# Narrow attention: row scores of single heads in a ring of three PSUM banks, raw and turned outputs in one bank, the first heads' terms transferred first

## The edit

- Row scores of each of the two heads have a bank of their own, out of a ring of three (banks 0, 1 and 6); the maxima are taken by one reduction for each head. The ring also hands out the bank for a batch's turned rows and for its projection.
- Raw and turned outputs share bank 7, one half each; the values of a quad wait until the quad before has been divided.
- The transfer that spreads the terms is issued as first group (four heads), for keys and queries, then the other three groups; steps 0 and 1 wait for the first group alone.
- The zero padding of the terms is written to DRAM during memory attention, not at the start of this block.

```diff
+    def save_padding(self, sp):
+        sp.wait_ge(self.zero_ready, 1)
+        for j in range(2):
+            for half in range(2):
+                sp.dma_start(self.saved[j, half][:, 3 * NK:, :], self.zero[:]).then_inc(self.pad_saved, 16)
...
-        o_bank, turn_bank = bank[6], bank[7]
+        o_cols, turn_cols = bank[7][:, 0:SEQ], bank[7][:, SEQ:]
+        row_banks = [bank[0], bank[1], bank[6]]
...
-        ring = []
+        ring = [("rows", i) for i in range(2 * 2)]
         for n in range(END):
-            if n % 2 == 0 and 0 <= (n - 4) // 2 < QUADS:
-                ring.append(("quad", (n - 4) // 2))
+            if n + 2 < STEPS:
+                ring += [("rows", 2 * (n + 2) + h) for h in range(2)]
...
         def wait_free(engine, what):
-            at = ring.index(what)
-            if at >= 1:
-                kind, i = ring[at - 1]
+            s = at_ring[what]
+            if s >= 3:
+                kind, i = ring[s - 3]
                 engine.wait_ge(freed[kind][0], freed[kind][1](i))
...
+                if half == 0:
+                    sp.wait_ge(given.pad_saved, 16 * 4)
+                spread = lambda j, some: sp.dma_start(
+                    op[j][half][:, some, :], saved[j, half].rearrange("(g i) s n -> (i s) g n", g=GROUPS)[:, some, :])
                 for j in (1, 0):
-                    sp.wait_ge(parts_saved[j][half], 16 * 4)
-                    sp.dma_start(op[j][half][:], saved[j, half].rearrange("(g i) s n -> (i s) g n", g=GROUPS))\
-                        .then_inc(terms_ready[half], 16)
+                    sp.wait_ge(parts_saved[j][half], 16 * 3)
+                    spread(j, slice(0, 1)).then_inc(first_terms_ready[half], 16)
+                for j in (1, 0):
+                    spread(j, slice(1, GROUPS)).then_inc(terms_ready[half], 16)
...
             def row_scores(n):
                 b, c, hp = place(n)
-                if n >= 1:
-                    pe.wait_ge(max_ready, n)
-                if n in (0, STEPS // 2):
+                if n % (STEPS // 2) == 0:
+                    pe.wait_ge(first_terms_ready[half_of(b)], 16 * 2)
+                if n % (STEPS // 2) == 2:
                     pe.wait_ge(terms_ready[half_of(b)], 16 * 2)
                 queries, keys, at = op[0][half_of(b)], op[1][half_of(b)], tokens(b)
+                for h in range(2):
+                    wait_free(pe, ("rows", 2 * n + h))
...
-                        ins = nc.tensor.matmul(rows_pair[:, h, qt * SEQ:(qt + 1) * SEQ],
+                        ins = nc.tensor.matmul(ring_bank(("rows", 2 * n + h))[:, qt * SEQ:(qt + 1) * SEQ],
...
             def values(u):
...
                 else:
-                    pe.wait_ge(oc_ready, u)
+                    pe.wait_ge(on_ready, u)
...
             def turn_quad(u):
-                wait_free(pe, ("quad", u))
...
             def maxima(n):
...
-                nc.vector.tensor_reduce(max_col[n % 2][:], rows_pair.rearrange("p h (q n) -> p h q n", q=QT), AX.X, ALU.max,
-                                        negate=True).then_inc(max_ready, 1)
+                for h in range(2):
+                    nc.vector.tensor_reduce(max_col[n % 2][:, h, :], ring_bank(("rows", 2 * n + h)).rearrange("p (q n) -> p q n", q=QT),
+                                            AX.X, ALU.max, negate=True).then_inc(max_ready, 1)
```

More of the change, by code:

```diff
@@ L658, in _ @@
             g.narrow.load(sp)
+            g.narrow.save_padding(sp)
         @block.gpsimd
         def _(pool):
+            nc.gpsimd.memset(g.narrow.zero[:], 0.0).then_inc(g.narrow.zero_ready, 1)
             nc.gpsimd.memset(v_hi[:, :, :, DK], 1.0).then_inc(v_ones, 1)
@@ L2093, in __init__ @@
         ]
+        self.saved = nc.dram_tensor("narrow_parts", [2, 2, NHEADS, 32, BANK], F16, kind="Internal").ap()
+        self.zero = ctx.enter_context(nc.sbuf_tensor("narrow_zero", [P, BANK], F16))
+        self.zero_ready, self.pad_saved = (nc.alloc_semaphore(name=f"narrow_{n}") for n in ("zero_ready", "pad_saved"))
+    def save_padding(self, sp):
[3 more added lines that the diff above has]
+                sp.dma_start(self.saved[j, half][:, 3 * NK:, :], self.zero[:]).then_inc(self.pad_saved, 16)
 def narrow_attention(nc, g, a):
@@ L2107, in narrow_attention @@
         TERMS = 3 * NK
-        saved = nc.dram_tensor("narrow_parts", [2, 2, NHEADS, 32, BANK], F16, kind="Internal").ap()
+        saved = given.saved
         parts = [[r.sb(f"n{name}_parts{half}", [P, 2, BANK], F16) for half in range(2)] for name in "qk"]
@@ L2115, in narrow_attention @@
         diag = [r.sb(f"n_max_diag{i}", [P, 2, QT, P], F16) for i in range(3)]
-        zero = r.sb("n_zero", [P, BANK], F16)
         ident_h, ones_h = r.sb("n_identity_h", [P, P], F16), r.sb("n_ones_h", [P, P], F16)
@@ L2123, in narrow_attention @@
         nb = NormBuffers(r, "narrow_norm")
-        x_biased, zero_ready, consts_ready, v_ones, xt_psum = (r.sem(n) for n in (
-            "x_biased", "zero_ready", "consts_ready", "v_ones", "xt_psum"))
+        x_biased, consts_ready, v_ones, xt_psum = (r.sem(n) for n in ("x_biased", "consts_ready", "v_ones", "xt_psum"))
         xt_ready = [r.sem(f"xt_ready{half}") for half in range(2)]
@@ L2131, in narrow_attention @@
         terms_ready = [r.sem(f"terms_ready{half}") for half in range(2)]
+        first_terms_ready = [r.sem(f"first_terms_ready{half}") for half in range(2)]
         rows_done, max_ready, diag_ready, scored, exp_ready, pv_done = (r.sem(n) for n in (
@@ L2137, in narrow_attention @@
         bank = [g.psum[:, i, :] for i in range(8)]
-        rows_pair, q_pair, k_pair, v_pair = (g.psum[:, i:i + 2, :] for i in (0, 2, 4, 6))
+        q_pair, k_pair, v_pair = (g.psum[:, i:i + 2, :] for i in (2, 4, 6))
         score_pair = [q_pair, k_pair]
-        o_bank, turn_bank = bank[6], bank[7]
+        o_cols, turn_cols = bank[7][:, 0:SEQ], bank[7][:, SEQ:]
+        row_banks = [bank[0], bank[1], bank[6]]
         place = lambda n: (n // 2 // GROUPS, n // 2 % GROUPS, n % 2)
@@ L2158, in narrow_attention @@
                 ring.append(("out", output_after[n]))
-        freed = {"quad": (on_ready, lambda i: i + 1), "turn": (ont_ready, lambda i: i + 1),
+        at_ring = {what: s for s, what in enumerate(ring)}
+        freed = {"rows": (max_ready, lambda i: i + 1), "turn": (ont_ready, lambda i: i + 1),
                  "out": (y_ready, lambda i: QT * (i + 1))}
+        ring_bank = lambda what: row_banks[at_ring[what] % 3]
         block = ctx.enter_context(nc.Block())
         def wait_free(engine, what):
-            at = ring.index(what)
-            if at >= 1:
-                kind, i = ring[at - 1]
+            s = at_ring[what]
+            if s >= 3:
+                kind, i = ring[s - 3]
                 engine.wait_ge(freed[kind][0], freed[kind][1](i))
@@ L2170, in _ @@
         def _(sp):
[L2171 to L2174, removed]
             for half in range(2):
@@ L2188, in _ @@
         def _(pool):
-            nc.gpsimd.memset(zero[:], 0.0).then_inc(zero_ready, 1)
             nc.gpsimd.memset(v_heads[:, :, :, NK], 1.0).then_inc(v_ones, 1)
@@ L2199, in spread_maxima @@
             def spread_maxima(n):
-                pool.wait_ge(max_ready, n + 1)
+                pool.wait_ge(max_ready, 2 * n + 2)
                 if n >= 3:
@@ L2226, in row_scores @@
                 b, c, hp = place(n)
-                if n >= 1:
-                    pe.wait_ge(max_ready, n)
-                if n in (0, STEPS // 2):
+                if n % (STEPS // 2) == 0:
+                    pe.wait_ge(first_terms_ready[half_of(b)], 16 * 2)
+                if n % (STEPS // 2) == 2:
                     pe.wait_ge(terms_ready[half_of(b)], 16 * 2)
                 queries, keys, at = op[0][half_of(b)], op[1][half_of(b)], tokens(b)
+                for h in range(2):
+                    wait_free(pe, ("rows", 2 * n + h))
+                if n == 1:
+                    pe.wait_ge(v_ready, 2)
                 for qt in range(QT):
@@ L2274, in values @@
                         head = ((2 * b + kt) * NHEADS + GH * c + j) * NW
-                        ins = nc.tensor.matmul(o_bank[32 * j:32 * (j + 1), 0:SEQ], v[:, head:head + 32],
+                        ins = nc.tensor.matmul(o_cols[32 * j:32 * (j + 1), :], v[:, head:head + 32],
                                                e[(2 * u + j // 2) % 4][:, j % 2, kt, :], start=(kt == 0), stop=(kt == 1))
@@ L2279, in turn_quad @@
             def turn_quad(u):
-                wait_free(pe, ("quad", u))
-                if u == 0:
-                    pe.wait_ge(v_ready, 2)
                 pe.wait_ge(oc_ready, u + 1)
                 for qt in range(QT):
-                    ins = nc.tensor.transpose(turn_bank[:, qt * P:(qt + 1) * P], oc[u % 2][:, qt * P:(qt + 1) * P], g.ident[:])
+                    ins = nc.tensor.transpose(turn_cols[:, qt * P:(qt + 1) * P], oc[u % 2][:, qt * P:(qt + 1) * P], g.ident[:])
                 ins.then_inc(oc_turned, 1)
@@ L2291, in turn_out @@
```

(12 more changed lines are left out.)

## The computation

```python
query = _split_heads(q @ Wq + bq)          # 4 x 16 heads x 256 x 8
key_ = _split_heads(k @ Wk + bk)
value = _split_heads(v @ Wv + bv)
logits = jnp.einsum('bhqd,bhkd->bhqk', query, key_) / jnp.sqrt(jnp.asarray(DEPTH, query.dtype))
attn = jax.nn.softmax(logits, axis=-1)
out = jnp.einsum('bhqk,bhkd->bhqd', attn, value)
B, H, S, d = out.shape
concat = out.transpose(0, 2, 1, 3).reshape(B, S, H * d)
return concat @ Wo + bo
# around it
x = _layernorm(x + _L1_xattn_ref(x, ctx_1024, ctx_1024, ...), axis=-1)
```

## The kernel as it stood

| | before |
|---|---|
| median of 3 runs | 861.3 us |
| profiled execution, its own time | 860.42 us |
| its span | 858.6 us |
| granted TensorE clock, mean (1 is full) | 0.869 |
| TensorE busy | 655.4 us (76%) |
| VectorE busy | 581.3 us (68%) |
| ScalarE busy | 439.6 us (51%) |
| GpSimd busy | 343.7 us (40%) |

### Profiler output for the unedited kernel

The page is one execution under the profiler, slowest core; times in us unless marked ns, Lnnn a source line. Parts: engine busy times, 40 slices in busy tenths (PEclk is TensorE's granted clock), DMA queues, the critical chain, the costliest instruction groups (busy, mean ns, idle before and its releaser), DMA issues. The chain is left out here.

```text
span 858.6 us, 19301 instructions
## 1 busy us (share of the span) xinstructions
PE 655.4 (76%) x7876; PEld 473.9 (55%) x7876; DVE 581.3 (68%) x1186; ACT 439.6 (51%) x680; POOL 343.7 (40%) x315
## 2 busy tenths in 40 slices
PE   7996799999998405892779798979798835988442
PEld 2332477777787204561557697847697822444232
DVE  3896677786865684327769769369877464676686
ACT  5662688686875102121469663468853422555143
POOL 6695396565555520000649700039810012443000
PEclk9899899999999755696689899989999966899685
DMA  6464200000000000000000000000000006000000
GB/s 231 181 224 128 53 2 3 3 3 2 3 3 3 6 0 1 9 11 0 0 2 2 2 2 2 3 0 2 2 2 2 2 24 196 2 2 1 1 0 24
DMA packets 20405, 24.44 MB, mean 28 GB/s; under 512 B 4232, under 2 KB 16720, under 8 KB 20320
## 3 DMA queue, kind: packets, MB, share of 16 engines
q1 hardware_dynamic: 19888, 23.22, 8.3%
q10 hardware_dynamic: 432, 0.01, 0.0%
HBM read 20.54 MB, written 2.69 MB: 27 GB/s over the span
## 5 line engine op out<-in xcount | busy, mean ns | idle before, releaser
L672 POOL TENSOR_TENSOR probs_lo<-probs,probs_hi 128x768 f16<-128x768 f32 x64 | 105.1, 1644 | 69.4 <-ACT probs L862 62.1
L919 DVE TENSOR_REDUCE max_cols<-banks 128x2 f16<-128x768 f32 x64 | 61.6, 962 | 19.9 <-PE banks L749 19.7
L861 ACT ACTIVATE probs_hi<-banks 128x768 f16<-128x768 f32 x64 | 51.8, 810 | 25.5 <-PE banks L771 25.1
L2336 ACT ACTIVATE n_probs<-banks 128x1024 f32<-128x1024 f32 x32 | 32.7, 1023 | 39.5 <-PE banks L2259 39.4
L2376 DVE TENSOR_REDUCE n_max_cols<-banks 128x4 f32<-128x1024 f32 x32 | 39.1, 1221 | 20.4 <-PE banks L2235 19.1
L2204 POOL TENSOR_TENSOR n_max_diag<-n_identity_h,n_max_cols 128x512 f16<-128x512 f16 x32 | 33.2, 1039 | 46.5 <-DVE n_max_cols L2376 46.5
L862 ACT ACTIVATE probs<-banks 128x768 f32<-128x768 f32 x64 | 51.5, 805 | 0.0
L1503 POOL TENSOR_TENSOR g_diag_products<-g_probs,identity_two 128x512 f32<-128x512 f32 x32 | 40.6, 1270 | 21.1 <-ACT g_probs L1817 13.0
L790 PE MATMUL banks<-values_hi,probs_hi 128*128 128x65 f16 x384 | 42.2, 195 | 6.7 <-DVE out_normal L936 3.8
L1496 POOL TENSOR_TENSOR g_values_lo<-g_values,g_values_hi 128x512 f16<-128x512 f32 x16 | 18.0, 1124 | 68.1 <-DVE g_values L1931 68.1
L1612 PE MATMUL banks<-g_values_hi,g_probs_cols_hi 128*128 128x65 f16 (+1 forms) x384 | 41.8, 199 | 2.8 <-DVE g_probs_cols_lo L1942 2.2
(11 more groups left out here) (484 smaller groups left out, 2192.9 us busy)
## 6 DMA issues: line engine op xcount, KB each, us to landing
c_wide<-ssm_c_rows SPq DMA_DIRECT2D x8, 512.0 KB, 3.9
abs_z<-ssm_c_rows SPq DMA_DIRECT2D x4, 512.0 KB, 4.3
soft_tail<-ssm_c_rows SPq DMA_DIRECT2D x4, 512.0 KB, 4.4
nk_terms<-narrow_parts SPq DMA_DIRECT2D x2, 512.0 KB, 3.9
nq_terms<-narrow_parts SPq DMA_DIRECT2D x2, 512.0 KB, 4.7
narrow_parts<-nk_parts SPq DMA_DIRECT2D x6, 128.0 KB, 3.5
narrow_parts<-nq_parts SPq DMA_DIRECT2D x6, 128.0 KB, 3.1
x_rows<-in_x_dram SPq DMA_DIRECT2D x1, 512.0 KB, 4.4
```

What stands on the lines that cost most here:

```text
L672: nc.gpsimd.tensor_tensor(flat(e_lo[n % 3][:]), flat(e[n % 2][:]), flat(e_hi[n % 3][:]), ALU.subtract)\
L861: nc.scalar.activation(e_hi[n % 3][:], banks_of(("unit", n))[:, :, 0:KEYS], ACT.Exp, scale=DK ** -0.5)
L919: nc.vector.tensor_reduce(max_col[n % 2][:].rearrange("p (h n) -> p h n", h=2)[:, :, 0], row_banks[:, :, 0:KEYS], AX.X, ALU.max, negate=Tr ...
```

## Expected

Two waits were taken to bound narrow attention: for the terms and first maxima at the start, and for each step's reduction in the loop. 861.3 - 3 - 4 gave about 854 us; expected 854.0, 848 to 859 in 8 of 10 cases.

## Timing with the edit

The edit saved 0.94% of the run time.

The changed kernel took 853.58 us (median of 6 runs, 852.78 to 855.79) against 861.93 us before; the ratio is 0.9906, 95% interval 0.9879 to 0.9933, so 5.8 to 10.4 us less. The span of the profiled execution fell from 858.6 to 851.6 us, by 7.0. Narrow attention, from its first transposes to the first instruction of its layer norm on VectorE, took 93.72 us before (703.49 to 797.21) and 87.23 us after (703.06 to 790.29). That is 6.49 us of the 7.0; the block began 0.43 us earlier, which is less than its start moved between two executions of the changed kernel (703.06 and 702.16 us).

A forecast was written before the change was run, and what follows sets the result against it.

The forecast's parts named there:

- start: Start of narrow attention: step 2's row scores come at about 720.3 us instead of 723.49, 3 us gained.
- loop: Loop of narrow attention: TensorE's waits for the reduction of the step before cost 5.6 us, of which 4 go away.
- tail: End of narrow attention, behind the last row scores: said to stay as it was.
- The sum of the prediction: Whole kernel: 861.3 less 3 at the start and 4 in the loop, about 854 us.
- The rest about when everything landed before: Start of narrow attention: terms after the first groups land near 720 us, about when all landed before.
- the way to a slower kernel: Loop: VectorE becomes the pace and adds 6 us while the start gains nothing visible, about 865 us.
- The padding: Zero padding of the terms: it lay in idle time of the queue, so moving it brings nothing.

## Afterwards

### Why the prediction was right

**The main cause.** Two waits of TensorE in narrow attention became shorter, and each alone is worth about 4.6 us, shown by kernels that had one part of the change each: the loop with three banks for row scores, with all terms transferred at once, measured 0.9946 of the time before (0.9920 to 0.9972), the early transfer of the first four heads' terms in the old loop 0.9946 (0.9921 to 0.9972), both together 0.9906 (0.9879 to 0.9933). Inside the block the sum by the traces is 3.8 (start) + 4.6 (loop) - 1.3 (clock) - 0.6 (tail) = 6.5 us, of 7.0 by which the profiled span fell.

The sum of the prediction, 854.0 us, met the 853.58 us in part by luck. The two mechanisms were right, but start and loop gained 1.4 us more than was counted, and clock and tail, which the sum left out, took 1.9 us away.

**The start was said to gain 3 us, and gained 3.8.** The prediction let the first groups land 2 us sooner and step 2 follow at 720.3 us. They landed 3.2 us sooner by the clock of the block, 2.1 us after their issue where the large transfer took 5.3, and steps 0 and 1 were done before the rest of the terms came, so step 2 started at 719.29 us, when the terms were there. "The rest about when everything landed before" held: 16.23 us after the start of the block, against 16.14.

**The loop was said to regain 4 of 5.6 us of waiting for maxima, and gained 4.6.** From the row scores of step 9 to those of step 31, at full clock in both traces, 11 pairs of steps shrank from 45.63 us (739.25 to 784.88) to 41.04 (736.34 to 777.38), 0.42 us each. TensorE's idle time before row scores fell from 5.6 to 1.2 us. The reason is the third bank: with a ring of only two, everything else as changed, TensorE waited again (0.50 us for the maxima of an ordinary step, 0.61 for the copy of a batch's turned rows), ordinary pairs took 3.96 us instead of 3.39, and the kernel took 866.0 us, 1.0031 of the time before. Without the third bank the half-size reductions gained nothing: the pairs were longer than the 3.80 us before. Sharing a bank between raw and turned outputs is of use because it frees the third one; it was not run alone.

**VectorE was named as the way to a slower kernel.** The prediction counted 1.4 us a step for two reductions instead of 1.22 for one, 6 us over the loop. Each took 682 ns, close to the 0.7 counted, but the two of a step overlap a little: 30 steps kept VectorE busy for 38.4 us instead of 36.6, only 1.8 us more, and it still waited 10.5 us for TensorE. With only two banks, where TensorE waits for them, the wait in an ordinary pair was 0.50 us instead of 0.35.

**What the sum left out.** First, the clock. In both traces the loop began at a granted clock of 0.5 (1.2 GHz), after TensorE had been idle for the terms, and it rose to 1 (2.4 GHz) 31.9 us after the start of the block in both, at 735.4 us before and 735.0 after, though row scores began 3.2 us earlier. This is the stretch of the rise in the trace before; the granted clock, a mean over the 2 us, is the last number but two, and the same stretch after has 0.76:

```profile
734.00:736.00 2.00, 2.00 (x17) 1.20 (x15) 1.37 (x4) 0.88 (x1) 0.96 (x1) 0.65 0.00 0
```

So 8 steps had their row scores at the lower level instead of 7, and by the row scores of step 9 the 3.8 us had shrunk to 2.5. This is not a law of the change: in a second trace of the changed kernel the clock rose 27.8 us after the start of the block, 7 steps had slow row scores, the start had gained 4.1 us at step 2 and 4.6 at step 9, and the block was 1.5 us shorter; with the ring of three banks alone, all terms transferred at once, it rose at 34.5. The Trainium skill's page "TensorE: Matmul & The Clock Gate" (Part 1: The HAM clock gate) says that the number of slow matmuls varies between runs of the same kernel; these traces agree, 27.8 and 31.9 us and 7 and 8 slow steps for one kernel. Second, the tail, which was said to stay: the values of the last four heads now wait for the division of the four before, 0.65 us, as the changed kernel's timeline shows:

```profile
784.70 1.07 PE L2293 MATMUL banks<-n_probs,n_values 128*32 128x256 f32 x16 [0.65 <-DVE n_out L2401]
```

From the last exponentials to the layer norm it took 8.15 us instead of 7.58.

**The padding was said to bring nothing.** It was not run alone. From the issue of the keys' parts to the issue of the first transfer of their terms it was 3.77 us before (708.82 to 712.59) and 3.85 after (708.38 to 712.23): nothing to be seen.

**What stays open.** First, how much of the early start would last if the clock never fell. With extra matmuls in the wait for the terms the clock stayed full and the block took 83.1 us, against 87.2 and 85.7 in the two traces of the changed kernel, although they held the first step back by 2 us; so in these traces the slow stretch cost the block some 2.6 to 4.1 us or more. But the total time did not show it (853.36 us): what follows the block took 63.2 us instead of 61.3. The same run with the terms transferred at once was held back even longer, by 5.2 us, and settles nothing. Second, whether two banks would do if TensorE waited for the bank of each head by itself: in every kernel here it waits for both before it starts a step.

### What to carry to other kernels

When a producer waits until a consumer has released all its buffers, cutting the work into smaller pieces need not help by itself. In this loop two halves in two banks made a pair of steps longer (3.96 us instead of 3.80), and two halves in a ring of three, one bank more than a step writes, removed the wait (3.39 us). A transfer whose first users need a quarter of it is worth splitting, if that quarter is issued first and the first steps take about as long as the rest takes to land. What an earlier start is worth at the end also hangs on the clock that TensorE runs at from there, which moves from execution to execution.

### What the runs showed of the hardware

In the first trace of the changed kernel TensorE's granted clock stayed at 0.5 while the rows show TensorE busy in every microsecond from 720 to 735 us. It rose 27.8 and 31.9 us after the start of the block in two executions of the same kernel, without any difference in their instructions. With 8 extra matmuls of 128x512 fp32 in the wait for the terms it was 1.00 from 710 to 730 us. Such a matmul took 0.885 us at full clock (7.08 us for 8, shown as 16 records).

What follows narrow attention, which none of the edits touches, took 61.3 to 61.6 us in five of the eight traces and 62.8 to 63.3 in three. The granted clock in the stretch from 16 to 20 us behind the end of the block was 0.86 to 0.96 in the five and 0.54 to 0.69 in the three, so that part, too, was longer where the clock was at its upper level later.

The first 128 KB of the terms were there 2.1 us after the issue of the queries' transfer, where the 512 KB transfer took 5.3 us. Two reductions of 128x512 fp32 in a row took 1.28 us together at 682 ns each; one of 128x1024 took 1.22.
